# Second attention: value sums of two steps taken together in every second step, and the group transposes taking turns in the natural-score banks

## The chip, the cores and the metric

The kernel runs on one core of one Trainium2 chip. The metric is the device time of one execution in microseconds (us); lower is better. Engines: PE (TensorE; matmuls, and PEld, its weight loads), DVE (VectorE), ACT (ScalarE), POOL (GpSimd), SP (the engine that issues most DMAs). They run side by side and meet at semaphores.

## The reference, cut to what matters

Two transformer layers over 2048 tokens of 128 features. The change touches only the attention of the second layer: 16 heads of 8 features, softmax over all 2048 keys, with the residual added.

```python
def _L1_attn_ref(x, qkv_w, qkv_b, fc_w, fc_b):
    ...
    attn = jax.nn.softmax(jnp.einsum('bhqd,bhkd->bhqk', q, k) * SCALE, axis=-1)
    out = jnp.einsum('bhqk,bhkd->bhqd', attn, v)
    ...
    return jnp.einsum('bnd,ed->bne', out, fc_w) + fc_b + x
```

Before it run the first layer (a spectral attention with a convolution, then a dense FFN), after it a mixture of eight experts.

## The kernel before, in words

The order on each engine is written out by hand; semaphores join the engines.

**Steps.** The second attention takes queries in 4 blocks of 512 (`TB`) and heads in 4 groups of 4 (`HG`, `G4`). A step `s` is one block, one head group and one tile of 128 keys (`kt = s % 16`), so there are 4 x 4 x 16 = 256 steps; 16 steps with the same block and head group are called a group here. For its four heads a step makes four score tiles with keys on the partitions (`scores`, L828: 32 rows of the array each, so that matmuls of different heads can stand in the array side by side), ACT takes the exponential of each (L484) into `probs`, and PE sums `probs` with the values (`values`, L806: four float32 matmuls side by side, in two passes each) into bank 6 of PSUM. The values of step s-1 are summed in step s, between its second and third score tile.

**Maxima, ahead.** The softmax subtracts each query's maximum inside the matmul: two rows of `Qb` hold minus the maximum. So the scores are computed a second time, queries on the partitions, `LEAD` = 20 steps ahead (`nat`, L768: two tiles for heads 0 and 1, two for heads 2 and 3), and DVE reduces each pair of tiles (`maxima`, L1215, 1024 columns). `nat` fills banks 0 and 1 (pair 0) or 2 and 3 (pair 1).

**Once a group.** DVE forms minus the maximum (`minus_max`, from L1223), PE turns it (`max_rows`, L780), DVE copies it to `mT` (L1241), and SP writes it to rows of `Qb` by eight DMAs of one row each (L277); the first step of the next group waits for these (`mrow_in`). At the other end, when a group's 16 value sums are done, ACT copies bank 6 to `U` (L478), PE turns it (`turn_outputs`, L794), and DVE divides by the sum (`normalise`, L1248 and L1252). `max_rows` ends step kt = 13 (`rows_kt`), `turn_outputs` ends step kt = 2 (`turn_kt`).

**Banks.** Score tiles take banks 4, 5 and 7 in turn, so a score tile waits for the exponential of the tile three before it. Both transposes use bank 7; around them, bank 7 is lent and the scores have two banks (the loop that makes `score_bank`).

Of the kernel before, what the change touches and what calls it, by code (L numbers as in the profile page):

```python
# [19 lines left out]
P = 128  # L20
# [13 lines left out]
G4 = 4  # L34
# [4 lines left out]
LEAD = 20  # L39
# [24 lines left out]
x2_ready kq_ready kq_hi kq_done v_ready v_copied q_filled nat_ready nat_max m_step mT_ready  # L64
mT_copied first_filled mrow_in st_ready exp_done pv_ready u_copied uT_ready u_rcp o_norm oT_ready oT_copied fc_ready
# [4 lines left out]
def adaln_pair(nc, x_in, consts_in, mods_in, spectral_in, ffn_in, attn_in, moe_in, out):  # L70
    with ExitStack() as ctx:
# [80 lines left out]
        with l1:  # L152
# [5 lines left out]
            probs = sb("probs", [P, 8, 512], where=l1)  # L158
# [64 lines left out]
        turn_kt, rows_kt = 2, 13  # L223
        score_bank, order = [], [4, 5, 7]
        for n in range(64):
            lent = any(4 * kt + 3 <= n <= 4 * kt + 6 for kt in (turn_kt, rows_kt))
            b = next(b for b in order if not (lent and b == 7))
            order = [o for o in order if o != b] + [b]
            score_bank.append(b)

        def items_since(n):

            return next(d for d in range(1, 64) if score_bank[(n - d) % 64] == score_bank[n])

        def last_in_bank_7(kt):
            return max(n for n in range(4 * kt + 4) if score_bank[n] == 7)

# [23 lines left out]
        def _(sp):  # L263
# [8 lines left out]
            def put_max(qb, hg):  # L272
                sp.wait_ge(sem.mT_copied, 4 * qb + hg + 1)
                for part in range(2):
                    for g in range(G4):
                        row = 32 * g + 24 + part
                        sp.dma_start(Qb[row:row + 1, hg, :].bitcast(F32),  # L277
                                     mT[4 * part + g:4 * part + g + 1, :].bitcast(F32)) \
                          .then_inc(sem.mrow_in, 16)
            with sp.Fori(0, TB) as qb:  # L280
                for hg in range(HG):
                    put_max(qb, hg)
            out_tiles = out.rearrange("(t p) d -> p t d", p=P)
# [37 lines left out]
        def _(act):  # L321
# [149 lines left out]
            def exps(qb, s):  # L471
                for g in range(G4):
                    if s % 16 == 0 and g == 2 and not (isinstance(qb, int) and qb == 0 and s < 16):

                        grp = 4 * qb + s // 16
                        act.wait_ge(sem.pv_ready, 16 * grp)
                        act.wait_ge(sem.o_norm, grp)
                        act.activation(U[:, :], bank(6), ACT.Copy).then_inc(sem.u_copied, 1)  # L478
                    n = 256 * qb + 4 * s + g
                    if g == 0:  # L480
                        if due(64 * qb + s - 1):
                            act.wait_ge(sem.pv_ready, 64 * qb + s - 1)
                    act.wait_ge(sem.st_ready, n + 1)
                    act.activation(probs[:, 4 * (s % 2) + g, :], bank(score_bank[4 * (s % 16) + g]), ACT.Exp, scale=SCALE1) \  # L484
                       .then_inc(sem.exp_done, 1)
# [9 lines left out]
            act.wait_ge(sem.o_norm, 16)  # L495
# [60 lines left out]
        def _(pe):  # L556
# [198 lines left out]
            def nat(qb, k, pair):  # L755

                hg, qt, c = k // 16 % 4, k % 16 // 4, k % 4
                item = 64 * qb + k
# [5 lines left out]
                if due(2 * item + pair - 1):  # L764
                    pe.wait_ge(sem.nat_max, 2 * item + pair - 1)
                for g in (2 * pair, 2 * pair + 1):
                    rows = slice(32 * g, 32 * g + 32)
                    last = pe.matmul(bank(g), Qb[rows, hg, qt * P:qt * P + P], Ks[rows, hg, c * 512:c * 512 + 512],  # L768
                                     start=True, stop=True)
                last.then_inc(sem.nat_ready, 1)  # L770

            def max_rows(qb, grp):

                pe.wait_ge(sem.m_step, 4 * (4 * qb + grp + 1))
                if due(4 * qb + grp):
                    pe.wait_ge(sem.o_norm, 4 * qb + grp)

                    pe.wait_ge(sem.exp_done, 256 * qb + 64 * (grp - 1) + last_in_bank_7(rows_kt) + 1)
                for qt in range(4):
                    last = pe.transpose(ps[0:8, 7, qt * P:qt * P + P], m2[:, qt, :], ident)  # L780
                last.then_inc(sem.mT_ready, 1)

            def turn_outputs(qb, grp):

                pe.wait_ge(sem.u_copied, 4 * qb + grp)
                pe.wait_ge(sem.o_norm, 4 * qb + grp)
                pe.wait_ge(sem.mT_copied, 4 * qb + grp + 1 if not (isinstance(qb, int) and 4 * qb + grp == 16) else 16)

                if isinstance(qb, int) and 4 * qb + grp == 16:
                    pe.wait_ge(sem.exp_done, 1024)  # L790
                else:
                    pe.wait_ge(sem.exp_done, 256 * qb + 64 * grp + last_in_bank_7(turn_kt) + 1)
                for qt in range(4):
                    last = pe.transpose(ps[:, 7, qt * P:qt * P + P], U[:, qt * P:qt * P + P], ident)  # L794
                last.then_inc(sem.uT_ready, 1)

            def values(qb, s):
# [5 lines left out]
                for g in range(G4):  # L803
# [3 lines left out]
                                     probs[:, 4 * (s % 2) + g, :], start=(kt == 0), stop=(kt == 15))  # L807
                last.then_inc(sem.pv_ready, 1)

            def step(qb, s):  # L810
                hg, kt = s // 16 % 4, s % 16
                last_block = isinstance(qb, int) and qb == TB - 1
                if kt == 0:
                    pe.wait_ge(sem.mrow_in, 128 * (4 * qb + s // 16 + 1))
                first = isinstance(qb, int) and qb == 0 and s == 0

                def scores(g):
                    n = 4 * kt + g
# [659 lines left out]
```

## Time and profile before

| | us |
|---|---|
| median of 3 runs | 1500.83 (1490.15 to 1508.8) |
| profiled execution, device time | 1476.69 |
| its span, first to last instruction | 1474.9 |
| PE busy | 1254.3 (85% of the span) |
| DVE busy | 873.9 (59%) |
| ACT busy | 796.4 (54%) |

The span is cut to one execution. The granted TensorE clock is shown as a share of full speed: 1.00 is 2.4 GHz, 0.50 is 1.2 GHz; its mean over the span is 0.857. A matmul's busy time contains its way through the pipeline, so a busy PE need not be a full one.

### The profile page before, as it was taken

The page shows a single profiled execution, that of the slowest core. Times are in us where ns is not written, and L with a number is a line of the kernel's source. Part 1 is how long each engine was busy: PE and PEld are TensorE (multiplying, and loading weights), DVE is VectorE, ACT ScalarE, POOL GpSimd, SP SyncE. Part 2 cuts the span into 40 slices and gives each one's busy share as a digit, 9 for nine tenths or more (in the row PEclk, how much of TensorE's full clock was granted, in tenths as well). Part 3 has the DMA queues.
Part 4 walks back from the last instruction along what each step waited for, and adds up shares of the span by engine and source line. Part 5 has one row for each costly group of instructions (what it writes and reads, how often), then busy time and mean ns, then how long its engine had stood idle before and what let it go on. Part 6 is the DMA issues. An engine that isn't in the chain of part 4 may idle for free.

```text
span 1474.9 us, 19855 instructions
## 1 busy us (share of the span) xinstructions
PE 1254.3 (85%) x6846; PEld 614.1 (42%) x6846; DVE 873.9 (59%) x1244; ACT 796.4 (54%) x1423; POOL 18.0 (1%) x25
## 2 busy tenths in 40 slices
PE   4657998888898888888879888888888869999998
PEld 4435887332222222223222222322222137787877
DVE  4766433797777785688875878977870052222222
ACT  3435432425666675577764767766765554344342
POOL 0010000000000000000000000000000000000000
PEclk9878999896768895698985889988985579999999
DMA  8000000000000000000000000000000000000000
GB/s 333 1 1 0 0 0 1 0 0 1 2 1 1 2 2 3 1 2 1 2 2 2 1 1 2 1 2 1 1 1 1 0 0 1 8 1 8 0 7 7
DMA packets 9279, 14.82 MB, mean 10 GB/s; under 512 B 4320, under 2 KB 8544, under 8 KB 8672
## 3 DMA queue, kind: packets, MB, share of 16 engines
q1 hardware_dynamic: 8896, 10.84, 2.1%
q10 hardware_dynamic: 288, 2.76, 0.5%
q8 instruction: 53, 0.87, 0.2%
q14 instruction: 42, 0.34, 0.1%
HBM read 12.29 MB, written 1.05 MB: 9 GB/s over the span
## 4 chain that ended last, share of the span: by engine, by line
PE 65%; DVE 13%; ACT 11%; SPq 4%; issue 4%; DMA 2%; DVEq 0%; ACTq 0%
PE ps L806 19%; PE ps L828 17%; PE ps L935 8%; ACT probs L484 8%; DVE mx L1215 5%; PE ps L676 5%; PE ps L678 4%; PE ps L677 4%; SPq L277 4%; DMA Qb<-mT 2%; ACT eh L536 2%; PE ps L713 1%; PE ps L916 1%; PE ps L794 1%; DMA x<-x_in 1%
## 5 line engine op out<-in xcount | busy, mean ns | idle before, releaser
L1215 DVE TENSOR_REDUCE mx<-ps 128x2 f32<-128x1024 f32 x512 | 606.3, 1219 | 176.1 <-PE ps L768 172.2
L484 ACT ACTIVATE probs<-ps 128x512 f32<-128x512 f32 x1024 | 534.3, 599 | 312.1 <-PE ps L828 310.3
L828 PE MATMUL ps<-Qb,Ks 32*128 32x512 f32 x1024 | 365.5, 569 | 112.0 <-ACT probs L484 69.2
L828 PEld LDWEIGHTS ps<-Qb,Ks 32*128 32x128 f32 x1024 | 144.2, 217 | 504.5 <-ACT probs L484 346.8
L806 PE MATMUL ps<-probs,V 128*16 128x512 f32 x2048 | 348.5, 746 | 0.0
L768 PE MATMUL ps<-Ks,Qb 32*128 32x512 f32 x1024 | 259.3, 557 | 14.3 <-DVE mx L1215 8.3
L536 ACT ACTIVATE eh<-ps,MW 128x512 f32<-128x512 f32 x128 | 88.0, 688 | 95.3 <-PE ps L678 94.5
L768 PEld LDWEIGHTS ps<-Ks,Qb 32*128 32x128 f32 x1024 | 104.9, 214 | 54.1 <-DVE mx L1215 36.0
L935 PEld LDWEIGHTS ps<-MW,eh 128*128 128x128 f32 x1024 | 118.3, 192 | 2.6
L935 PE MATMUL ps<-MW,eh 128*128 128x128 f32 x1024 | 119.2, 275 | 0.0
L1358 DVE SCALAR_TENSOR_TENSOR acc<-ps,gate,acc 128x128 f32<-128x128 f32 x128 | 36.0, 345 | 129.3 <-PE ps L935 128.9
L806 PEld LDWEIGHTS ps<-probs,V 128*16 128x16 f32 x2048 | 40.9, 98 | 79.3 <-ACT probs L484 53.9
L676 PE MATMUL ps<-hT,ew 128*128 (+1 forms) x128 | 56.7, 443 | 2.9
L677 PE MATMUL ps<-hT,ew 128*128 (+1 forms) x128 | 50.4, 394 | 0.0
L678 PE MATMUL ps<-hT,ew 128*128 (+1 forms) x128 | 50.4, 393 | 0.0
L1248 DVE RECIPROCAL rden<-ps 128x16 f32<-128x16 f32 x16 | 4.0, 249 | 76.5 <-PE ps L794 76.5
L1170 DVE TENSOR_TENSOR act_b<-bf,act_b 128x512 fp32r<-128x512 f32 x16 | 11.1, 692 | 58.8 <-ACT bf L435 58.8
L742 PE MATMUL ps<-hT,AW 128*128 128x512 f32 x64 | 36.8, 674 | 1.0 <-ACT hT L337 1.0
L676 PEld LDWEIGHTS ps<-hT,ew 128*128 128x128 f32 x128 | 24.0, 188 | 26.7 <-ACT eh L536 21.6
L676 PE MATMUL ps<-act_a,h 128*128 128x512 f32 x64 | 25.2, 394 | 1.8 <-DVE act_a L1147 1.8
L678 PEld LDWEIGHTS ps<-hT,ew 128*128 128x128 f32 x128 | 24.0, 188 | 5.7
L441 ACT ACTIVATE act_c<-ps,FW 128x512 f32<-128x512 f32 x16 | 11.0, 686 | 27.5 <-PE ps L678 27.5
(214 smaller groups left out, 1014.7 us busy)
## 6 DMA issues: line engine op xcount, KB each, us to landing
MW<-moe_in SPq DMA_DIRECT2D x1, 4454.0 KB, 23.9
FW<-ffn_in SPq DMA_DIRECT2D x1, 2824.5 KB, 12.4
Qb<-mT SPq DMA_DIRECT2D x128, 2.0 KB, 1.7
SW<-spectral_in ACTq DMA_DIRECT2D x1, 1479.5 KB, 9.7
DW<-mods_in ACTq DMA_DIRECT2D x1, 1219.0 KB, 6.3
x<-x_in SPq DMA_DIRECT2D x4, 256.0 KB, 10.9
out<-x SPq DMA_DIRECT2D x4, 256.0 KB, 2.3
AW<-attn_in SPq DMA_DIRECT2D x1, 836.5 KB, 14.0
```

What stands on the lines that cost most here:

```text
L277: sp.dma_start(Qb[row:row + 1, hg, :].bitcast(F32), mT[4 * part + g:4 * part + g + 1, :].bitcast(F32)) \
L484: act.activation(probs[:, 4 * (s % 2) + g, :], bank(score_bank[4 * (s % 16) + g]), ACT.Exp, scale=SCALE1) \
L536: act.activation(eh[:, e % 2, fb, :], bank(fb % 2), ACT.Relu, bias=mw["eb1"][:, col:col + 1]).then_inc(sem.eh_copied, 1)
L676: pe.matmul(to, w[0], v[0], start=start, stop=False)
L677: pe.matmul(to, w[0], v[1], start=False, stop=False)
L678: return pe.matmul(to, w[1], v[0], start=False, stop=stop)
L742: pe.matmul(bank(4 + n % 4), aw[("kw1", "qw1")[kq]][:, hg * P:hg * P + P], hT[:, tb * 512:tb * 512 + 512], start=True, stop=True).then_inc ...
L768: last = pe.matmul(bank(g), Qb[rows, hg, qt * P:qt * P + P], Ks[rows, hg, c * 512:c * 512 + 512], start=True, stop=True)
L806: last = pe.matmul(ps[32 * g:32 * g + VW, 6, :], V[:, kt, col:col + VW], probs[:, 4 * (s % 2) + g, :], start=(kt == 0), stop=(kt == 15))
L828: pe.matmul(bank(score_bank[n]), Ks[rows, hg, kt * P:kt * P + P], Qb[rows, hg, :], start=True, stop=True).then_inc(sem.st_ready, 1)
L935: last = pe.matmul(ps[:, 2 + e % 2, qt * P:qt * P + P], eh[:, e % 2, fb, qt * P:qt * P + P], mw["ew2"][:, col:col + P], start=(fb == 0), s ...
L1215: dve.tensor_reduce(mx[:, k // 16 % 2, k % 16 // 4, k % 4, 2 * pair:2 * pair + 2], ps[:, 2 * pair:2 * pair + 2, :], AX, ALU.max) \
```

## The change

Value sums: odd steps sum the values of steps s-3 and s-2, one after the other; even steps sum none. `probs` grows from 8 to 16 tiles. The transposes leave bank 7: natural-score pairs, `max_rows` and `turn_outputs` form one sequence (`turns`) whose entries use banks 0 and 1 or 2 and 3 by turns, each waiting until the entry two before it has been read (`bank_read`). Score tiles then have banks 4, 5 and 7 always. `LEAD` is 21, `rows_kt` is 12, and the maximum's rows are written by two DMAs of four rows each.

```diff
-LEAD = 20
+LEAD = 21
...
-            probs = sb("probs", [P, 8, 512], where=l1)
+            probs = sb("probs", [P, 16, 512], where=l1)
...
+        score_bank = [(4, 5, 7)[n % 3] for n in range(255)] + [5]
+        turn_kt, rows_kt = 2, 12
...
+        for s in range(256):
+            if 0 < s <= 256 - LEAD:
+                turns.append(("nat", s - 1 + LEAD, 1))
+            if s < 256 - LEAD:
+                turns.append(("nat", s + LEAD, 0))
+            if s % 16 == turn_kt and s > 16:
+                turns.append(("turn", s // 16))
+            if s % 16 == rows_kt and s < 240:
+                turns.append(("rows", s // 16 + 1))
...
+                    sp.dma_start(Qb[24 + part:P:32, hg, :].bitcast(F32), mT[4 * part:4 * part + 4, :].bitcast(F32)) \
+                      .then_inc(sem.mrow_in, 16)
...
-                    if s % 16 == 0 and g == 2 and not (isinstance(qb, int) and qb == 0 and s < 16):
+                    if s % 16 == 1 and g == 2 and not (isinstance(qb, int) and qb == 0 and s < 16):
...
-                            act.wait_ge(sem.pv_ready, 64 * qb + s - 1)
+                        if due(64 * qb + s - 3):
+                            act.wait_ge(sem.pv_ready, 64 * qb + s - 3)
...
+                at = turn(qb, "nat", k, pair)
+                if due(at - 1):
+                    pe.wait_ge(sem.bank_read, at - 1)
...
+                pe.wait_ge(sem.bank_read, turn(qb, "rows", grp) - 1)
...
+                pe.wait_ge(sem.bank_read, turn(qb, "turn", grp) - 1)
...
                 scores(1)
-                if not first:
-                    values(qb, s - 1)
+                if s % 2 and not (first_block and s < 3):
+                    values(qb, s - 3)
+                    values(qb, s - 2)
                 scores(2)
...
             for s in range(4, 64):
                 step(TB - 1, s)
+            values(TB - 1, 62)
             values(TB - 1, 63)
```

On PE, inside the loop over the blocks, an ordinary step before (L828 the step's own scores, L768 natural scores, L806 values) reads:

```order
L806 MATMUL ps<-probs,V 16x512 x3
L804 REGISTER_ALU
L806 MATMUL ps<-probs,V 16x512
L828 MATMUL ps<-Qb,Ks 128x512
L765 ISA
L768 MATMUL ps<-Ks,Qb 128x512 x2
L821 REGISTER_ALU
L828 MATMUL ps<-Qb,Ks 128x512
L821 REGISTER_ALU
L828 MATMUL ps<-Qb,Ks 128x512
L768 MATMUL ps<-Ks,Qb 128x512 x2
L821 REGISTER_ALU
```

The same place after the change, where scores are L830, natural scores L785 and values L814:

```order
L814 MATMUL ps<-probs,V 16x512 x8
L828 REGISTER_ALU
L830 MATMUL ps<-Qb,Ks 128x512
L782 REGISTER_ALU
L785 MATMUL ps<-Ks,Qb 128x512 x2
L828 REGISTER_ALU
L830 MATMUL ps<-Qb,Ks 128x512
L828 REGISTER_ALU
L830 MATMUL ps<-Qb,Ks 128x512
L782 REGISTER_ALU
L785 MATMUL ps<-Ks,Qb 128x512 x2
L828 REGISTER_ALU
```

One block of eight value matmuls now stands where two blocks of four stood. Eight score tiles and four natural pairs follow it in one stretch; the rest of that stretch, up to the next block, repeats these rows.

On PE at the end of step kt = 12 after the change, the transposes of the maxima (L794 there) stand between a natural pair and the next step's:

```order
L785 MATMUL ps<-Ks,Qb 128x512 x2
L828 REGISTER_ALU
L830 MATMUL ps<-Qb,Ks 128x512
L791 REGISTER_ALU
L792 REGISTER_ALU
L794 MATMUL ps<-CW,m 8x128 x4
L828 REGISTER_ALU
L830 MATMUL ps<-Qb,Ks 128x512
L782 REGISTER_ALU
L785 MATMUL ps<-Ks,Qb 128x512 x2
L828 REGISTER_ALU
L830 MATMUL ps<-Qb,Ks 128x512
```

Before, they (L780) ended step kt = 13, in bank 7, which no natural pair uses:

```order
L768 MATMUL ps<-Ks,Qb 128x512 x2
L821 REGISTER_ALU
L828 MATMUL ps<-Qb,Ks 128x512
L774 REGISTER_ALU
L778 REGISTER_ALU
L780 MATMUL ps<-CW,m 8x128 x4
L821 REGISTER_ALU
L828 MATMUL ps<-Qb,Ks 128x512
```

The transposes moved one step earlier, and they and the natural pair behind them now wait for DVE's reading of the shared banks.

## Rows read from the trace of the kernel before

**Rows 1.** The page: the chain that ended last, by engine.

```profile
PE 65%; DVE 13%; ACT 11%; SPq 4%; issue 4%; DMA 2%; DVEq 0%; ACTq 0%
```

**Rows 2.** Stretches: length; busy us (count) of PE, PEld, DVE, ACT, POOL; granted clock.

```profile
547.10:613.90 66.80, 58.89 (x264) 15.65 (x264) 39.75 (x39) 34.13 (x65) 0.62 (x1) 0.55 0.01 2
823.50:869.00 45.50, 37.78 (x267) 13.51 (x267) 39.44 (x39) 33.85 (x65) 0.62 (x1) 1.00 0.01 2
340.00:1116.00 776.00, 663.56 (x3934) 212.26 (x3934) 584.39 (x576) 509.07 (x974) 7.39 (x12) 0.82 0.01 1
1116.00:1183.00 67.00, 57.00 (x204) 12.50 (x202) 0.55 (x2) 34.04 (x65) 0.00 (x0) 0.50 0.00 0
```

**Rows 3.** Timeline, a step at full clock: start, length, engine, line, what, idle before.

```profile
684.83 0.50 PE L828 MATMUL ps<-Qb,Ks 32*128 32x512 f32 x1
...
685.36 2.06 ACT L484 ACTIVATE probs<-ps 128x512 f32<-128x512 f32 x4 [0.57 <-PE ps L828]
685.41 2.36 DVE L1215 TENSOR_REDUCE mx<-ps 128x2 f32<-128x1024 f32 x2 [0.28 <-PE ps L768]
...
686.01 0.50 PE L828 MATMUL ps<-Qb,Ks 32*128 32x512 f32 x1 [0.34 <-ACT probs L484]
...
686.44 1.09 PE L806 MATMUL ps<-probs,V 128*16 128x512 f32 x8
686.88 0.65 PE L806 MATMUL ps<-probs,V 128*16 128x512 f32 x4
687.46 0.50 PE L828 MATMUL ps<-Qb,Ks 32*128 32x512 f32 x1
```

**Rows 4.** Timeline, a step at half clock.

```profile
607.91 0.79 PE L828 MATMUL ps<-Qb,Ks 32*128 32x512 f32 x1
608.73 2.07 ACT L484 ACTIVATE probs<-ps 128x512 f32<-128x512 f32 x4 [1.48 <-PE ps L828]
609.38 0.79 PE L828 MATMUL ps<-Qb,Ks 32*128 32x512 f32 x1 [0.25 <-ACT probs L484]
610.10 1.91 PE L806 MATMUL ps<-probs,V 128*16 128x512 f32 x8
610.93 1.08 PE L806 MATMUL ps<-probs,V 128*16 128x512 f32 x4
611.94 0.79 PE L828 MATMUL ps<-Qb,Ks 32*128 32x512 f32 x1
```

**Rows 5.** Timeline, the first two steps, where no value sum stands yet.

```profile
340.89 3.05 ACT L484 ACTIVATE probs<-ps 128x512 f32<-128x512 f32 x6 [24.08 <-PE ps L828]
```

**Rows 6.** End of a group: timeline; then a wait, us in total, times, longest.

```profile
698.33 0.26 DVE L1223 TENSOR_REDUCE mn<-mx 128x16 f32<-128x64 f32 x1
699.37 2.36 DVE L1215 TENSOR_REDUCE mx<-ps 128x2 f32<-128x1024 f32 x2
703.47 4.92 SPq L277 DMA_DIRECT2D Qb<-mT  x8
PE ps L828 <- DMA Qb<-mT: 36.5, 14, 3.6
```

**Rows 7.** Timeline of DVE behind the outputs' transposes.

```profile
719.59 0.25 DVE L1248 RECIPROCAL rden<-ps 128x16 f32<-128x16 f32 x1
720.19 3.69 DVE L1215 TENSOR_REDUCE mx<-ps 128x2 f32<-128x1024 f32 x3
```

**Rows 8.** Granted clock by stretch, columns as in rows 2.

```profile
709.60:713.20 3.60, 3.55 (x19) 1.04 (x19) 1.24 (x2) 1.74 (x4) 0.00 (x0) 0.53 0.00 0
1101.90:1105.60 3.70, 2.68 (x18) 0.73 (x14) 1.29 (x5) 2.57 (x6) 0.00 (x0) 1.00 0.00 0
1105.60:1108.00 2.40, 1.99 (x10) 0.81 (x14) 0.68 (x1) 0.92 (x3) 0.00 (x0) 0.52 0.00 0
668.80:672.10 3.30, 3.30 (x15) 0.89 (x15) 1.62 (x3) 1.34 (x4) 0.00 (x0) 0.50 0.00 0
672.10:680.00 7.90, 7.38 (x55) 2.75 (x53) 7.22 (x8) 5.96 (x12) 0.00 (x0) 0.99 0.01 2
```

More of the change, by code:

```diff
@@ L219, in spectrum, with score, turn, turn_bank @@
             return ps[:, b, 0:4 * 2 * M].rearrange("p (c r f) -> p r c f", r=2, f=M)
[L223 to L229, printed above, removed]
-        def items_since(n):
-            return next(d for d in range(1, 64) if score_bank[(n - d) % 64] == score_bank[n])
-        def last_in_bank_7(kt):
-            return max(n for n in range(4 * kt + 4) if score_bank[n] == 7)
+        score_bank = [(4, 5, 7)[n % 3] for n in range(255)] + [5]
+        turn_kt, rows_kt = 2, 12
+        turns = [("nat", k, pair) for k in range(17) for pair in range(2)] + [("rows", 0)] \
+            + [("nat", k, pair) for k in range(17, LEAD) for pair in range(2)]
+        for s in range(256):
[7 more added lines that the diff above has]
+                turns.append(("rows", s // 16 + 1))
+        turns.append(("turn", 16))
+        turn_at = {t: i for i, t in enumerate(turns)}
+        A_BLOCK = 2 * 64 + 2 * HG
+        def score(n):
+            return bank(score_bank[n % 256])
+        def items_since(n):
+            return next(d for d in range(1, 256) if score_bank[(n - d) % 256] == score_bank[n % 256])
+        def turn(qb, what, i, *pair):
+            if isinstance(qb, int):
+                return turn_at[(what, (64 if pair else HG) * qb + i) + pair]
+            return A_BLOCK * (qb - 1) + turn_at[(what, (64 if pair else HG) + i) + pair]
+        def turn_bank(qb, what, i, *pair):
+            at = turn(qb if isinstance(qb, int) else 1, what, i, *pair)
+            return 2 * (at % 2)
         stacks = [(0, 0, tb) for tb in range(TB)] + [(1, 0, 0)] + [(0, 1, tb) for tb in range(TB)] \
@@ L272, in put_max @@
             def put_max(qb, hg):
[L273 removed]
+                sp.wait_ge(sem.bank_read, turn(qb, "rows", hg) + 1)
                 for part in range(2):
[L275 to L280, printed above, removed]
+                    sp.dma_start(Qb[24 + part:P:32, hg, :].bitcast(F32), mT[4 * part:4 * part + 4, :].bitcast(F32)) \
+                      .then_inc(sem.mrow_in, 16)
+            for hg in range(HG):
+                put_max(0, hg)
+            with sp.Fori(1, TB - 1) as qb:
                 for hg in range(HG):
                     put_max(qb, hg)
+            for hg in range(HG):
+                put_max(TB - 1, hg)
             out_tiles = out.rearrange("(t p) d -> p t d", p=P)
@@ L1264, in step @@
                     copy_max_rows(qb, grp + 1)
-                if ahead:
-                    maxima(qb, s + LEAD, (1,))
-                if kt == rows_kt - 2 and not (last_block and grp == 3):
-                    minus_max(qb, grp + 1)
             for n in range(early):
@@ L1273, in _ @@
                 for half in range(2):
-                    maxima(0, k, (half,))
+                    maxima(0, k, half)
                     some_stacks, some_values = between(2 * k + half)
@@ L1280, in _ @@
             minus_max(0, 0)
-            maxima(0, 16)
+            for pair in range(2):
+                maxima(0, 16, pair)
             copy_max_rows(0, 0)
             dve.wait_ge(sem.v_copied, NT // 2)
-            dve.memset(bank(6), 0.0).then_inc(sem.o_norm, 1)
+            dve.memset(bank(6), 0.0).then_inc(sem.u_zero, 1)
             for k in range(17, LEAD):
-                maxima(0, k)
+                for pair in range(2):
+                    maxima(0, k, pair)
             for s in range(4):
```

112 lines of the change are left out of this document (46 added, 66 removed).

## The prediction, made before the changed kernel was run

> **What bounds the kernel now.** I read the page's chain first: PE holds 65% of it, DVE 13%, ACT 11% [rows 1]. A share over the whole span hides the stages, so next came the stretches. The 256 steps run from 340 to 1183 us. The first 15 groups take 776 us, 51.7 each, at a mean granted clock of 0.82; since the clock knows two levels (2.4 and 1.2 GHz), (1 - 0.82) / 0.5 = 36% of that time is at half clock. One group ran wholly at full clock in 45.5 us, one almost wholly at half in 66.8, and the last group, all at half, took 67 [rows 2]. So two things set the time: the step's own chain at either clock, and how much of the time the clock is down.
>
> The timeline shows the chain. At full clock a step is 687.46 - 684.83 = 2.63 us [rows 3]. Its links: a score tile starts, and 0.53 later ACT begins its exponential (685.36); this takes 0.60, since four in a row take 2.06 and start 0.49 apart; 0.05 later (686.01) PE may use the freed bank for the score tile three further on; 0.43 later (686.44) the value sums start; after 1.02 (687.46) comes the next score tile. 0.53 + 0.60 + 0.05 + 0.43 + 1.02 = 2.63. DVE needs 2.36 of it and waits 0.28, ACT waits 0.57: neither binds. At half clock the same links are 0.82, 0.60, 0.05, 0.72 and 1.84, in all 4.03 [rows 4].
>
> **The change, term by term.** *A pair of steps.* In the new order the stretch between two value blocks holds eight score tiles. The first after a block is number n, the last before the next block is n + 7, and with three banks that one needs the bank of n + 4: five exponentials must pass, not one. ACT's cadence stays 0.49, as where no value sum stands between: six take 3.05 [rows 5]. So a pair at full clock is 0.53 + 4 x 0.49 + 0.60 + 0.05 + 0.43 + the block. The block's four passes: two now take 1.02, a pass 0.44 (686.44 to 686.88) [rows 3], so 1.02 + 0.88 = 1.90. The sum is 5.47 against 2 x 2.63 = 5.27: the pair gets 0.2 slower. At half clock a pass is 0.83 (610.10 to 610.93) [rows 4], the block 1.84 + 1.66 = 3.50, the pair 0.82 + 1.96 + 0.60 + 0.05 + 0.72 + 3.50 = 7.65 against 8.06: 0.4 faster. What is saved is one drain behind the values and one bank handover; what is paid is ACT's rate, which the shorter stretch hid. DVE's four maxima take 4 x 1.22 = 4.88 of a pair at the most and stay hidden at 5.47.
>
> *Group transposes.* They now stand in the sequence of natural pairs and wait for DVE. In a pair that begins at 0, the two maxima before them end near 1.8 and 2.95 (the first begins 0.58 after the score tile, two take 2.36 [rows 3]), the third near 4.1. The natural pair behind the transposes must wait for that third one instead of the second, and the score tile before the value block stands behind it in PE's queue: 4.13 instead of 3.12, 1.0 us. For the maxima's rows DVE also begins late, because `minus_max` (698.33 to 699.37, 1.04 us) [rows 6] is longer than the 0.8 that DVE has left at the end of a pair: 1.25 us in all. DVE's division behind the outputs' transposes (0.60, from 719.59 to 720.19) [rows 7] lies beside the value block of 1.90; without that cover it would cost its 0.60. Together 2.25 us a group. Bounds: 0 if the natural pair turns out not to be last, 3.9 if the copy and the division (0.6 to 1.0) came on top. ACT's copy of bank 6 and the number of instructions of the other kinds stay.
>
> *The maximum's rows.* PE waited 36.5 us for their DMAs, 14 times; eight issues take 4.92, one about 0.6 [rows 6]. With two, and a step earlier, the last lands about 6 x 0.6 + 2.6 = 6 us earlier, against waits of 2.6 on average and 3.6 at most. This wait goes. Nothing else is late there: the next thing that step needs is its bank.
>
> So a group is 8 x 5.47 + 2.25 = 46.0 at full clock (45.5 before: the wait removed is spent again on the pairs and the transposes), and 8 x 7.65 + 2.25 = 63.5 at half (67). The last group: 61.2 + 1.0 + 1.7 for the value sums of step 62, which now stand behind the last score tile: 63.9, so -3.
>
> *The clock* decides. Before, it fell at the wait for the rows: 0.53 in the stretch behind it [rows 8]. That cause goes. But it also fell at 1105.6 with no such wait: in the 3.7 us before, the natural scores had just ended, and PE ran 18 instructions, eight of them value passes, against 267 in 45.5 us, 5.9 a microsecond, in the steady group [rows 2, 8]. The new order makes stretches that are thinner than that: between two value blocks lie 0.53 + 1.96 + 0.60 + 0.05 + 0.43 = 3.6 us with 16 small matmuls and no value pass, and 4.8 us where the maxima's rows are turned. I expect the clock to fall there in most groups. It comes back when PE is dense, as in the 3.3 us with the outputs' transposes after which it is 0.99 [rows 8]; the long value block at half clock (3.50) should help it back sooner. From the end of kt = 12 to the next group's kt = 2 lie six steps; I take five at half clock, 5 x 3.8 = 19 us of 51, or 37% of the time. On this the Trainium skill has a rule, under "TensorE: Matmul & The Clock Gate", section "A second HAM failure mode: psum-queue depth-cycling": a PE that idles briefly and often between groups of matmuls can swing between the two clocks. It speaks against the change; the fall at 1105.6 agrees. By that rule alone the sum would be that of the second rival below, by the rows it is the one that follows.
>
> *Sum.* With 37% of the time at half, a group is 1 / (0.63 / 46.0 + 0.37 / 63.5) = 51.2 (the same rule gives 51.4 for before, from 45.5 and 67 at 36%; measured 51.7). 15 x (51.2 - 51.7) = -7.5, and -3: 1476.7 - 10.5 = **1466 us**. The sum starts from the profiled execution (device time 1476.69, span 1474.9). The runs shown of before lie higher, median 1500.83; I put that down to more time at half clock and add nothing, since my 37% is not taken from that one execution.
>
> **Rivals.** *The clock holds* (under 15% at half): the wait for the rows was what brought it down, and that is gone. For it: a whole group at 1.00 [rows 2]. Against: the fall at 1105.6. 0 to 15% gives 46.0 to 48.0 a group, 1388 to 1418 us. *The clock stays down* (over 55%), which ends slower: the stretches without values, in every pair, bring it down again soon after each return, as one group before stayed at 0.55 throughout [rows 2]. At 70% a group is 57.0 and the time 1553; it passes 1531 at 63%. Against it: the denser block at half clock. *The pair shrinks to DVE's time*, 4.88: if PE could run scores further ahead. For it: ACT waits 0.57 a step now. Against: the three banks. It gives 8 x 4.88 + 2.25 = 41.3 at full clock, 47.4 a group at 37%, and 1409 us.
>
> **How the numbers follow.** Forecast (15 to 55% at half, 1418 to 1511): 0.58. Clock holds: 0.15. Clock stays down: 0.22. Shorter pairs: 0.05. The range 1395 to 1525 leaves out a quarter of the second, about 0.04, and of the third what lies above 60%, about 0.15. A measurement of this kernel can tell about 2% from no change: 1471 and 1531. Below 1471 lie over half of the forecast's stretch (0.33), the second case and the last: 0.53. Above 1531 lies 0.14. The rest, 0.33, is within 2%.
>
> **What would show it.** In the changed profile: pairs of 5.4 to 5.5 us at full clock and 7.6 to 7.7 at half; no wait for the rows' DMAs; about 1 us more in the pairs that hold transposes; PE waiting for DVE's maxima there; a clock of 0.75 to 0.9 over the 15 groups, with its falls behind kt = 12 and its returns near kt = 2. It is wrong if pairs are at 5.0 or under, if the mean clock is over 0.93 or under 0.72, or if the first steps of a group still wait.

## The result and the profile after

The changed kernel takes 1579.34 us (median of 10 runs, 1568.44 to 1580.36), the kernel before 1491.51 (10 runs, 1478.86 to 1508.8). The ratio is 1.058, 95% interval 1.055 to 1.062: **5.8% slower**, where 1466 and a range of 1395 to 1525 had been forecast. Ratios, here and below, compare those executions of each kernel that lie within 1.5% of its fastest, so a ratio need not be that of the two medians. The profiled execution of the changed kernel took 1579.87 us (span 1578.1, clock 0.802), against the 1476.69 of before.

Its chain, by engine, to be read beside [rows 1]:

```profile
PE 76%; DVE 12%; ACT 8%; issue 3%; DMA 1%; SPq 0%; DVEq 0%; ACTq 0%
```

SPq has gone from 4% to nothing and DMA from 2% to 1%: the wait for the maximum's rows [rows 6] is away, and no wait of PE for `Qb<-mT` is left. But PE has gone from 65% to 76% of a longer span.

For all comparisons below I cut the second attention at the copies of bank 6 into `U`, one for each group: from the first copy to the 15th are 14 whole groups, and from there to the 16th is the last one. Stretches of the kernel before and of the changed one (length; busy us and count of PE, PEld, DVE, ACT, POOL; granted clock; DMA share; GB/s):

```profile
392.10:1118.30 726.20, 621.65 (x3683) 198.00 (x3683) 544.12 (x538) 475.77 (x910) 6.78 (x11) 0.82 0.01 1
1118.30:1183.50 65.20, 55.19 (x194) 12.22 (x194) 0.55 (x2) 32.95 (x63) 0.00 (x0) 0.50 0.00 1
```

```profile
412.40:1231.70 819.30, 759.47 (x3675) 250.35 (x3675) 533.57 (x534) 464.46 (x911) 6.74 (x11) 0.73 0.00 1
1231.70:1286.60 54.90, 50.14 (x190) 14.35 (x190) 0.55 (x2) 30.10 (x59) 0.00 (x0) 0.65 0.00 1
```

A group went from 51.9 us (726.20 / 14) to 58.5 (819.30 / 14), with nearly as many instructions and 138 us more of busy PE, while the clock fell from 0.82 to 0.73. The whole difference of the two spans, 103.2, is 20.3 ahead of the first copy, 93.1 in the 14 groups and -10.3 in the last (the copies between groups stand a step later now, so the first and the last of these say less).

Where it goes inside a group, the timeline of PE shows. A pair of steps of the changed kernel (L830 scores, L814 value sums; start, length):

```profile
536.64 0.50 PE L830 MATMUL ps<-Qb,Ks 32*128 32x512 f32 x1
...
537.83 0.98 PE L830 MATMUL ps<-Qb,Ks 32*128 32x512 f32 x2 [0.45 <-ACT probs L502]
...
539.78 0.76 PE L830 MATMUL ps<-Qb,Ks 32*128 32x512 f32 x1
540.47 3.27 PE L814 MATMUL ps<-probs,V 128*16 128x512 f32 x16
543.67 0.49 PE L830 MATMUL ps<-Qb,Ks 32*128 32x512 f32 x1
```

The score tile that opens the pair takes 0.50, the one ahead of the value sums 0.76, the one after them 0.49: full clock, half clock, full clock. The granted clock of this pair and the next says the same:

```profile
536.40:539.80 3.40, 2.95 (x20) 1.39 (x16) 2.58 (x3) 2.62 (x6) 0.00 (x0) 0.99 0.00 0
539.80:543.20 3.40, 3.40 (x19) 0.72 (x19) 2.04 (x2) 1.40 (x3) 0.00 (x0) 0.51 0.01 2
543.30:546.60 3.30, 2.86 (x17) 1.21 (x13) 2.36 (x3) 2.40 (x5) 0.00 (x0) 1.00 0.00 0
546.70:550.00 3.30, 3.30 (x16) 0.88 (x19) 2.16 (x2) 1.53 (x4) 0.00 (x0) 0.50 0.03 5
```

So the clock does not fall once in a group; **it falls at the end of the value-free stretch of nearly every pair and comes back at the end of the value block**, and nearly all of the block runs at half clock: 543.67 - 540.47 = 3.20 us. The pair, from one 0.50 or 0.49 score tile to the next, takes 7.03. Counted in the timeline, 111 of the 112 value blocks of the 14 groups take over 2.5 us. One pair escapes, wholly at full clock:

```profile
633.09 0.49 PE L830 MATMUL ps<-Qb,Ks 32*128 32x512 f32 x1
...
636.65 1.91 PE L814 MATMUL ps<-probs,V 128*16 128x512 f32 x16
638.50 0.49 PE L830 MATMUL ps<-Qb,Ks 32*128 32x512 f32 x1
```

It takes 638.50 - 633.09 = 5.41 us, its block 1.85. With 8 pairs of 7.03 and the forecast's 2.25 us for the transposes a group is 58.5, the measured mean. (The other pairs without a transpose run from 6.1 to 7.7 us; their mean is 7.05.)

PE's waits that answer to [rows 6] (us in total, times, longest):

```profile
PE ps L830 <- ACT probs L502: 56.8, 131, 2.5
...
PE ps L785 <- DVE mx L1219: 8.0, 26, 0.9
...
PE ps L794 <- DVE mx L1219: 6.6, 15, 1.6
PE ps L802 <- DVE mx L1219: 4.8, 14, 0.4
```

The new waits, at both transposes (L794, L802), hold 11.4 us in all. They can't be the 103.2.

**The theory after the result.** T: pairing leaves a stretch of 3.6 us in which PE runs only matmuls of 32 rows and waits for exponentials; in it the clock falls, and the block of values behind it pays. Rival A: the transposes in the natural-score banks, and PE's waits for DVE, cost it. Rival B: five exponentials to a pair cost it, at any clock.

### The profile page after: what moved, and what is told of

Its sections match the earlier page's. It is cut to its first block, busy times and chain, and to the rows that moved or that the text cites. A ratio compares the mean times of both kernels' runs of the same rounds, so it can differ in the third digit from the quotient of the medians.

```text
span 1578.1 us, 19915 instructions
## 1 busy us (share of the span) xinstructions
PE 1413.6 (90%) x6846; PEld 680.3 (43%) x6846; DVE 866.8 (55%) x1244; ACT 783.2 (50%) x1423; POOL 18.0 (1%) x25
## 3 DMA queue, kind: packets, MB, share of 16 engines
HBM read 12.29 MB, written 1.05 MB: 8 GB/s over the span
## 4 chain that ended last, share of the span: by engine, by line
PE 76%; DVE 12%; ACT 8%; issue 3%; DMA 1%; SPq 0%; DVEq 0%; ACTq 0%
PE ps L814 26%; PE ps L830 18%; PE ps L939 7%; DVE mx L1219 6%; PE ps L785 5%; PE ps L693 5%; ACT probs L502 4%; PE ps L695 4%; PE ps L694 4%; ACT eh L553 1%; PE ps L759 1%; PE ps L730 1%; PE ps L794 1%; PE ps L920 1%; DMA x<-x_in 1%
## 5 line engine op out<-in xcount | busy, mean ns | idle before, releaser
L1219 DVE TENSOR_REDUCE mx<-ps 128x2 f32<-128x1024 f32 x512 | 596.1, 1218 | 278.0 <-PE ps L785 271.5
L502 ACT ACTIVATE probs<-ps 128x512 f32<-128x512 f32 x1024 | 521.4, 617 | 397.8 <-PE ps L830 391.0
L830 PE MATMUL ps<-Qb,Ks 32*128 32x512 f32 x1024 | 449.8, 570 | 56.8 <-ACT probs L502 56.8
L814 PE MATMUL ps<-probs,V 128*16 128x512 f32 x2048 | 412.4, 949 | 0.0
L830 PEld LDWEIGHTS ps<-Qb,Ks 32*128 32x128 f32 x1024 | 175.7, 214 | 404.0 <-ACT probs L502 204.2
L785 PE MATMUL ps<-Ks,Qb 32*128 32x512 f32 x1024 | 272.8, 569 | 13.3 <-DVE mx L1219 8.0
L814 PEld LDWEIGHTS ps<-probs,V 128*16 128x16 f32 x2048 | 61.1, 123 | 203.5 <-issue 104.1
L785 PEld LDWEIGHTS ps<-Ks,Qb 32*128 32x128 f32 x1024 | 104.5, 222 | 63.4 <-DVE mx L1219 49.2
L694 PE MATMUL ps<-hT,ew 128*128 (+1 forms) x128 | 50.5, 394 | 0.0
L1174 DVE TENSOR_TENSOR act_b<-bf,act_b 128x512 fp32r<-128x512 f32 x16 | 11.1, 692 | 58.8 <-ACT bf L455 58.8
L683 PE MATMUL ps<-CW,z 128*128 128x128 f32 x48 | 12.6, 435 | 15.9 <-DVE z L991 15.9
```

The source lines that it names most:

```text
L502: act.activation(probs[:, 4 * (s % 4) + g, :], score(n), ACT.Exp, scale=SCALE1) \
L694: pe.matmul(to, w[0], v[1], start=False, stop=False)
L785: last = pe.matmul(bank(turn_bank(qb, "nat", k, pair) + g % 2), Qb[rows, hg, qt * P:qt * P + P], Ks[rows, hg, c * 512:c * 512 + 512], star ...
L814: last = pe.matmul(ps[32 * g:32 * g + VW, 6, :], V[:, kt, col:col + VW], probs[:, 4 * (s % 4) + g, :], start=(kt == 0), stop=(kt == 15))
L830: pe.matmul(score(n), Ks[rows, hg, kt * P:kt * P + P], Qb[rows, hg, :], start=True, stop=True).then_inc(sem.st_ready, 1)
L1219: dve.tensor_reduce(mx[:, k // 16 % 2, k % 16 // 4, k % 4, 2 * pair:2 * pair + 2], ps[:, at:at + 2, :], AX, ALU.max).then_inc(sem.bank_rea ...
```

## The experiments

### Undo the pairing, or do it alone

`e1_single`: the changed kernel, with the value sums of one step in each step.

```diff
-                if s % 2 and not (first_block and s < 3):
-                    values(qb, s - 3)
+                if not (first_block and s < 2):
                     values(qb, s - 2)
```

> The changed kernel, with the value sums taken one step at a time again: every step holds one block of 16 value matmuls, of the step two before, where the changed kernel has none in even steps and two in odd ones. All else of the change stays (maxima in the natural-score banks, outputs' and maximum's transposes there, two DMAs for the rows, 16 tiles of exponentials). Clock theory (T): taking two value blocks together leaves a stretch of 8 score matmuls and 8 natural-score matmuls at whose end the clock falls, so every double block runs at half clock; with the blocks apart the clock holds for most of a group, and there is no wait for the rows: mean clock over 0.85 in the second attention, groups of 44 to 49 us, 1380 to 1440 us in all. Rival A (the transposes in the natural-score banks and PE's waits for DVE's maxima cost it): it stays at 1500 or more, groups over 54 us. Rival B (only the bare chain of five exponentials to a pair costs it, at any clock): about 1490 to 1520 with the clock as low as before, 0.82 or less.

Measured: 1389.85 us (1386.49 to 1392.61, 4 runs), ratio to the kernel before 0.938 (0.929 to 0.947). Its stretches, a step of its PE, and PE's waits for the maxima:

```profile
413.10:1037.90 624.80, 544.78 (x3675) 187.09 (x3675) 541.09 (x535) 474.88 (x910) 6.78 (x11) 0.98 0.01 2
1037.90:1097.60 59.70, 50.84 (x190) 11.37 (x190) 0.55 (x2) 30.81 (x59) 0.00 (x0) 0.51 0.00 1
```

```profile
639.81 1.05 PE L814 MATMUL ps<-probs,V 128*16 128x512 f32 x8
640.79 0.50 PE L830 MATMUL ps<-Qb,Ks 32*128 32x512 f32 x1
...
642.39 1.05 PE L814 MATMUL ps<-probs,V 128*16 128x512 f32 x8
```

```profile
PE ps L785 <- DVE mx L1218: 12.8, 40, 0.9
PE ps L794 <- DVE mx L1218: 9.1, 14, 1.6
```

A group takes 44.6 us at a clock of 0.98, with the same 3675 PE instructions as in the changed kernel. The stretch without values is 642.39 - 640.79 = 1.6 us. The transposes in the natural-score banks are still there, and so are PE's waits for DVE's maxima: 21.9 us here, 19.4 at L785, L794 and L802 in the changed kernel. So rival A falls.

`e2_pairs_alone`: the kernel before, with the pairing and its 16 tiles of exponentials, and nothing else of the change.

```diff
 ...
-                if not first:
-                    values(qb, s - 1)
+                if s % 2 and not (isinstance(qb, int) and qb == 0 and s < 3):
+                    values(qb, s - 3)
+                    values(qb, s - 2)
 ...
```

> The kernel before, with the pairing alone: value sums of two steps together in every odd step, 16 tiles of exponentials, the copy of the sums one step later. Bank 7 stays lent to the transposes, the maximum's rows go by eight DMAs, 20 natural-score tiles ahead. Clock theory (T): pairs of 6.9 to 7.0 us with the clock at full over the even step and at half over the value block, as in the changed kernel, mean clock 0.70 to 0.76; 1560 to 1620 us, since the wait for the eight DMAs of rows may stay too. Rival A (the transposes in the natural-score banks cost it, the pairing does not): 1500 or less. Rival B (the longer chain at any clock): 1490 to 1540, with the clock at 0.82 or so.

Measured: 1579.99 us (1578.4 to 1581.69, 4 runs), ratio 1.067 (1.057 to 1.077), the time of the whole change. Its 14 groups, and its waits for the rows:

```profile
410.80:1231.60 820.80, 726.13 (x3679) 241.40 (x3679) 538.03 (x536) 465.93 (x911) 6.78 (x11) 0.76 0.01 1
```

```profile
PE ps L828 <- DMA Qb<-mT: 15.7, 7, 3.3
```

58.6 us a group: the pairing by itself is enough for all of the loss. From e1 to the changed kernel it costs 189 us, from the kernel before, which loses part of its clock already, to e2 some 90.

`e4_two_dmas`: the kernel before, with the maximum's rows brought by two DMAs in place of eight.

```diff
-                    for g in range(G4):
-                        row = 32 * g + 24 + part
-                        sp.dma_start(Qb[row:row + 1, hg, :].bitcast(F32), ...
+                    sp.dma_start(Qb[24 + part:P:32, hg, :].bitcast(F32), mT[4 * part:4 * part + 4, :].bitcast(F32)) \
 ...
```

> The kernel before, with the maximum's rows brought by two DMAs of four rows in place of eight of one row (the part of the change that should remove the wait of 36.5 us in 14 pieces). My prediction's price of that wait: 2.6 us a group over 14 groups. Clock theory (T): a wait of PE is also a place where the clock falls in the kernel before, so more than the 36.5 us may come back: 1400 to 1460 us. If the wait is worth itself alone: 1450 to 1460. If the rows then come no earlier, since what they wait for is the same: 1485 to 1495.

Measured: 1409.29 us (1388.35 to 1412.28, 4 runs), ratio 0.944 (0.928 to 0.959). Its 14 groups:

```profile
408.50:1054.70 646.20, 557.08 (x3683) 190.12 (x3683) 543.99 (x539) 474.01 (x910) 6.78 (x11) 0.93 0.01 2
```

The wait for the rows is gone from its waits. A group takes 46.2 us, 5.7 less than before, where the wait itself was 36.5 / 14 = 2.6: the rest came with the clock, 0.82 to 0.93. So one small part of the change brings nearly all that e1 has. What e1 has besides (the natural-score banks, 21 tiles ahead, the moved order, values summed two steps behind) shows no gain that can be told from noise: 1409 and 1390 differ by 1.4%, and the two intervals overlap. What clock it still loses is lost behind another stop: twice, where the loop over the blocks turns, PE stands for 2.7 us that nothing else accounts for, and the 60 us around it run at 0.66.

```profile
551.02 0.49 PE L825 MATMUL ps<-Qb,Ks 32*128 32x512 f32 x1 [2.73 <-issue]
```

```profile
540.00:600.00 60.00, 52.07 (x267) 14.50 (x264) 39.81 (x39) 33.77 (x66) 0.62 (x1) 0.66 0.01 2
```

### Fill the stretch

`e3_scores_twice`: the changed kernel with each score matmul issued twice, the second into the same bank.

```diff
+                    pe.matmul(score(n), Ks[rows, hg, kt * P:kt * P + P], Qb[rows, hg, :], start=True, stop=True)
                     pe.matmul(score(n), Ks[rows, hg, kt * P:kt * P + P], Qb[rows, hg, :],
                               start=True, stop=True).then_inc(sem.st_ready, 1)
```

> The changed kernel with every score matmul issued twice, one behind the other into the same bank: 1024 more matmuls of 128x512 in the second attention, the output is the same. A step has 8 score matmuls in place of 4, each pair 8 more. Clock theory (T): the stretch between two value blocks is fuller, the clock does not fall there; pairs take 5.6 to 6.0 us at full clock, groups 46 to 50 us, mean clock over 0.85: 1410 to 1480 us, so faster than the changed kernel though it does more work. Rivals A and B (waits for DVE, or a longer chain): the added matmuls lie on the chain or beside it, none shortens anything: 1580 us or more, up to 1580 + 16 x 8 x 8 x 0.22 = 1805 if all of them are on the path.

Measured: 1588.97 us (1584.43 to 1594.25, 4 runs), ratio 1.072 (1.061 to 1.083). T's forecast of the time was missed. Its 14 groups, a value block at full clock, then the two parts of a pair in which the clock fell:

```profile
414.30:1237.00 822.70, 765.59 (x4571) 317.29 (x4574) 533.36 (x534) 470.67 (x911) 6.75 (x11) 0.81 0.01 1
```

```profile
640.28 1.91 PE L814 MATMUL ps<-probs,V 128*16 128x512 f32 x16
```

```profile
700.20:704.30 4.10, 3.65 (x28) 2.14 (x24) 3.34 (x3) 3.38 (x7) 0.61 (x1) 0.96 0.00 0
704.30:707.60 3.30, 3.30 (x17) 0.49 (x16) 1.28 (x2) 0.71 (x2) 0.00 (x0) 0.53 0.00 0
```

The stretch of this pair holds 28 PE instructions in 4.1 us where it held 20 in 3.4, and the clock still falls at its end: the value block that follows runs at 0.53. But not every pair loses it: 71 of the 112 blocks take over 2.5 us, 111 in the changed kernel, and the clock of the groups is 0.81 in place of 0.73. So the filling did hold the clock in a part of the pairs, and the time does not show it, since the added matmuls lengthen a pair at full clock too, from 5.41 to 5.87 us (732.04 to 737.91 in this trace). Whether matmuls over all 128 rows do better than these of 32, which use a quarter of the array's rows, the next two kernels test.

`e6_fill2` and `e7_fill4`: the changed kernel with matmuls over all 128 rows, 2 or 4 in each even step, ahead of the natural scores and into the bank that these then overwrite.

```diff
 ...
+                for i in range(fill):
+                    pe.matmul(bank(turn_bank(qb, "nat", k, pair) + i % 2), Qb[:, hg, qt * P:qt * P + P],
+                              Ks[:, hg, c * 512:c * 512 + 512], start=True, stop=True)
                 for g in (2 * pair, 2 * pair + 1):
 ...
```

> The changed kernel with 2 more matmuls in each even step, one ahead of each pair of natural scores, into the bank that these then write: all 128 rows of Q and K, 128x512, the output is the same. (Doubling the scores did not hold the clock: those matmuls use 32 rows each.) Clock theory (T): full-array matmuls in the stretch without values keep the clock from falling in part or all of the pairs; a pair at full clock is 5.41 us in the changed kernel's trace, with up to 2 x 0.21 more: 5.4 to 5.9 us, groups 45 to 50 us, clock over 0.85, 1400 to 1480 us: faster by 100 us or more while it does 480 matmuls more. If 2 are too few, some pairs hold and some do not: 1500 to 1570. Rivals (the pairs cost it by their chain or by waits, not by the clock): 1580 to 1580 + 15 x 8 x 0.42 = 1630.

> As the one with 2 more matmuls in each even step, but with 4 (two ahead of each pair of natural scores). Clock theory (T): the clock holds in nearly all pairs, over 0.92 in the second attention; pairs 5.6 to 6.3 us at full clock, groups 46 to 53 us, 1420 to 1510 us; if 2 held it already, this one is slower than that one by up to 15 x 8 x 0.42 = 50 us. Rivals (chain or waits, not the clock): slower than the changed kernel, 1600 to 1680.

Measured: with 2, 1464.86 us (1451.36 to 1499.34, 10 runs), ratio 0.990 (0.986 to 0.994); with 4, 1425.65 (1421.55 to 1433.9, 4 runs), ratio 0.966 (0.960 to 0.972). The 14 groups of each, then a pair of the one with 4:

```profile
409.60:1138.00 728.40, 713.07 (x3893) 256.57 (x3893) 541.92 (x534) 475.95 (x910) 6.75 (x11) 0.87 0.01 2
```

```profile
408.80:1085.60 676.80, 658.75 (x4111) 255.11 (x4111) 550.95 (x535) 475.83 (x910) 6.79 (x11) 0.98 0.01 2
```

```profile
643.15 1.91 PE L817 MATMUL ps<-probs,V 128*16 128x512 f32 x16
644.99 0.49 PE L833 MATMUL ps<-Qb,Ks 32*128 32x512 f32 x1
...
648.64 1.91 PE L817 MATMUL ps<-probs,V 128*16 128x512 f32 x16
```

Work of no use for the result makes the changed kernel 114 and 154 us *faster*, and more of it more so. With 4 the clock is 0.98, 8 of the 112 blocks take over 2.5 us, and a pair is 648.64 - 643.15 = 5.49 us; with 2 some pairs hold and some do not (43 blocks over 2.5 us, a clock of 0.87, and a spread of 48 us between executions). That settles that the loss goes through the clock. It leaves little of rival B: the pair's chain at full clock is 5.4 to 5.5, two steps of e1 are 5.2, and 8 x 15 x 0.25 is 30 us of the 189.

### Shorten the stretch

`e9_apart`: the changed kernel, still with two value blocks in the odd step, but the newer step's block behind the fourth score.

```diff
                     values(qb, s - 3)
-                    values(qb, s - 2)
                 scores(2)
 ...
                 scores(3)
+                if s % 2 and not (first_block and s < 3):
+                    values(qb, s - 2)
```

> The changed kernel with the two value blocks of an odd step set apart within it: the older step's after the second score as now, the newer step's after the fourth. The stretch without values is then 6 scores and 6 or 8 natural scores long in place of 8 and 8. Clock theory (T): the clock falls later or not in every pair: between the changed kernel and the one with a block in every step, 1430 to 1560 us, mean clock 0.76 to 0.92. If the length of the stretch does not matter, only that the two blocks stand in one step: 1570 to 1590.

Measured: 1397.08 us (1379.85 to 1403.73, 4 runs), 182 us under the changed kernel and below what T expected. Not for its clock: 0.907 over the span lies within T's 0.76 to 0.92. What T had not counted on is a shorter pair. The kernel before had a median of 1477.98 (13 runs) beside it. The 14 groups, a pair, and a fall of the clock (L794 turns the maximum's rows at kt = 12):

```profile
392.20:1046.50 654.30, 599.42 (x3671) 202.72 (x3671) 541.66 (x534) 472.49 (x910) 6.78 (x11) 0.90 0.01 2
```

```profile
641.52 1.05 PE L814 MATMUL ps<-probs,V 128*16 128x512 f32 x8
...
643.92 0.50 PE L830 MATMUL ps<-Qb,Ks 32*128 32x512 f32 x1
643.92 0.50 PE L785 MATMUL ps<-Ks,Qb 32*128 32x512 f32 x2
...
646.51 1.05 PE L814 MATMUL ps<-probs,V 128*16 128x512 f32 x8
...
888.18 0.50 PE L785 MATMUL ps<-Ks,Qb 32*128 32x512 f32 x2 [0.66 <-DVE mx L1220]
...
889.31 0.60 PE L794 MATMUL ps<-CW,m 128*8 128x128 f32 x4 [0.56 <-DVE mx L1220]
...
891.25 1.91 PE L814 MATMUL ps<-probs,V 128*16 128x512 f32 x8
```

The longest stretch without values in an ordinary pair is now 646.51 - 643.92 = 2.6 us and the pair 646.51 - 641.52 = 4.99, shorter than two single steps (5.2) and than a pair of the changed kernel at full clock (5.41). The clock mostly holds: 44 of 224 blocks take over 1.2 us instead of 1.05. In the 14 groups each such run of blocks begins behind one of the two transposes, as here behind those of the maximum's rows, where PE waited 0.66 and 0.56 for DVE, or, once each, where the loop over the blocks turns and where the natural scores end; none begins in an ordinary pair. So what costs is not that two blocks share a step, but that they stand side by side.

`e10_apart_fill1` and `e11_apart_fill2` put the two findings together: e9 with one or two full-array matmuls in each even step, as in e6, and in both four in each of the last 19 steps, as in e8 below.

> The changed kernel with the two value blocks set apart within the odd step, one full-array matmul more ahead of the first natural scores of each even step, and four more full-array matmuls in each of the last 19 steps, which have no natural scores. A pair with its blocks apart at full clock took 4.99 us in the trace of the kernel that only sets them apart, whose clock is still half in parts (0.907 over the span, 1380 to 1404 us). Clock theory (T): the added matmuls hold the clock there too: pairs 5.0 to 5.2 us, groups 41 to 45 us, clock over 0.94, 1335 to 1385 us, under every kernel so far. Rival (the added matmuls cost what they take, one is too little to hold the clock): 1397 to 1425.

> As the one with one more full-array matmul in each even step, but with two (one ahead of each pair of natural scores). Clock theory (T): clock over 0.95; pairs 5.0 to 5.4 us, groups 42 to 46 us, 1345 to 1400 us; if one held the clock already, this one is the slower of the two by up to 15 x 8 x 0.21 = 25 us. Rival (the added matmuls cost what they take): 1410 to 1450.

Measured: 1547.11 us (1532.65 to 1555.89, 6 runs), ratio 1.053 (1.045 to 1.062), and 1512.97 (1485.11 to 1545.11, 7 runs), ratio 1.015 (1.005 to 1.025). T's forecasts and the rivals' missed for both, and both kernels are over 100 us slower than e9. The 14 groups of e10, those of e11, and a pair of e10 (L784 is the added matmul):

```profile
410.70:1207.70 797.00, 744.31 (x3800) 229.58 (x3800) 539.01 (x534) 486.37 (x910) 6.78 (x11) 0.79 0.01 1
```

```profile
406.30:1160.70 754.40, 744.61 (x3909) 239.88 (x3909) 538.39 (x534) 495.74 (x910) 6.75 (x11) 0.86 0.01 1
```

```profile
642.67 0.50 PE L840 MATMUL ps<-Qb,Ks 32*128 32x512 f32 x1
643.10 0.50 PE L784 MATMUL ps<-Ks,Qb 128*128 128x512 f32 x1
643.53 0.50 PE L788 MATMUL ps<-Ks,Qb 32*128 32x512 f32 x2
...
645.86 1.05 PE L824 MATMUL ps<-probs,V 128*16 128x512 f32 x8
...
651.46 1.05 PE L824 MATMUL ps<-probs,V 128*16 128x512 f32 x8
```

Even at full clock a pair of e10 takes 651.46 - 645.86 = 5.60 us, 0.6 more than in e9, for one added matmul. It starts 0.43 after the score tile ahead of it, and the natural scores 0.43 after it; in e9 the natural scores start in the same hundredth of a microsecond as a score tile, and in e7 two added matmuls, one behind the other, take 0.73 together, so that the second starts about 0.23 after the first. The Trainium skill says under "TensorEngine Tiling (Array Packing)", section "Tiling Modes", that a change of the tiling mode drains the engine; the 0.43 on both sides agree. So the filling makes the stretch longer, 645.86 - 642.67 = 3.2 us instead of 2.6, and the clock falls more often (0.79, 0.86) than without it (0.90): 124 and 70 of 224 blocks take over 1.2 us, 44 in e9. That the longer stretch is what brings it down is the likely reading; no run sets it apart from the added matmuls themselves. In e7 four of them, two and two, filled time in which PE waited for exponentials anyway (56.8 us of such waits in the changed kernel, 10.5 in e7).

### The last group

In e1 the last group, whose steps have no natural scores left, takes 59.7 us at 0.51. `e8_single_filled` is e1 with four full-array matmuls in each of its last 19 steps, into banks that are free there.

```diff
 ...
+            def fill(qb, hg, kt):
+                if 16 * hg + kt == 66 - LEAD:
+                    pe.wait_ge(sem.bank_read, turn(qb, "rows", 3) + 1)
+                for i in range(2):
+                    pe.matmul(bank(turn_bank(qb, "rows", 3) + i), Ks[:, hg, kt * P:kt * P + P], Qb[:, hg, :],
+                              start=True, stop=True)
 ...
```

> The kernel with value sums of one step at a time and all else of the change (1390 us), with four more full-array matmuls, 128x512, in each of the last 19 steps, where no natural scores are left: into a pair of the natural-score banks that is free there. In that kernel's trace the last group takes 59.7 us at a clock of 0.51, the groups before it 44.6 us at 0.98. Clock theory (T): the clock holds in the last group too, which then takes 43 to 50 us: 1373 to 1382. Rival: the last group is slow for another reason than the clock, or the added matmuls lie on the path at either clock (19 x 4 x 0.21 to 0.43 us): 1390 to 1422.

Measured: 1402.06 us (1376.84 to 1472.29, 4 runs), ratio 0.951 (0.940 to 0.962): no gain over e1 in the median. Its last group:

```profile
1029.40:1083.80 54.40, 54.35 (x248) 19.37 (x248) 0.55 (x2) 33.69 (x59) 0.00 (x0) 1.00 0.00 1
```

The clock is 1.00, as T says, but the group takes 54.4 us, not 43 to 50: PE is busy for all of it (54.35). With no exponentials to wait for, the added matmuls and each change between them and the rest lie on the path. Since the spread was wide, e1 and this kernel ran once more, together.

> The kernel with value sums one step at a time and all else of the change, once more (1386 to 1393 us when it ran first), beside the one with added matmuls in the last steps, on the same chip. If its clock holds as reliably as in the first runs: 1380 to 1400 in nearly every execution. If the wide spread of the filled kernel (1377 to 1472) lies in the groups that both have alike: some executions over 1410 here too.

> The kernel with the added matmuls in the last 19 steps, once more (1376.84 in the profiled execution, median 1402 of four). Clock theory (T): the last group takes 43 to 50 us in place of 59.7, so it is 10 to 17 us under the kernel without them in executions in which the groups before run alike. Rival: no gain in the median, since its other groups lose their clock more often.

Measured: 1393.53 us (1380.78 to 1414.19, 8 runs), ratio 0.948 (0.941 to 0.956), and 1391.95 (1372.83 to 1413.3, 6 runs), ratio 0.943 (0.929 to 0.957). The last groups take 59.8 and 54.5 us, so the 5 us are real there; but executions of either kernel differ by 30 to 40 us (one of the filled kernel by more) in how often the clock falls in the groups before, and a gain of 5 can't be told from that. Inconclusive in the time; of the two, e1 is the simpler one to keep.

The last group also shows the other side of the pairing. With no natural scores left, e1, which spreads its blocks evenly, stays at half clock there (0.51, 59.7 us); the changed kernel has the same instructions in it, paired, at 0.65 in 54.9 us, and e9 0.69 in 50.5. What holds the clock in the groups before does not hold it here.

Stretch without values in an ordinary pair at full clock, what is added to it, and what the 14 groups did, in one table (clock and group from the profiled execution, median from all):

| kernel | us without values | added in it | clock | us a group | median us |
|---|---|---|---|---|---|
| e1 (and again) | 1.6 | none | 0.98 (0.92) | 44.6 (46.2) | 1390 (1394) |
| e9 | 2.6 | none | 0.90 | 46.7 | 1397 |
| changed | 3.6 | none | 0.73 | 58.5 | 1579 |
| e3 | 4.0 | 8 of 32 rows | 0.81 | 58.8 | 1589 |
| e10 | 3.2 | 1 of 128 rows | 0.79 | 56.9 | 1547 |
| e11 | 3.2 | 2 of 128 rows | 0.86 | 53.9 | 1513 |
| e6 | 3.6 | 2 of 128 rows | 0.87 | 52.0 | 1465 |
| e7 | 3.7 | 4 of 128 rows | 0.98 | 48.3 | 1426 |

In these kernels, without filling, the clock is lower where the stretch is longer; at about one length (changed, e6, e7), it is higher with more full-array work in the stretch. The last group of e1, at 0.51 with a block in every step, shows that the stretch without values alone does not decide. What exactly the chip weighs stays open.

## Why the prediction was wrong, step by step

**The chain at full clock: right.** A pair was put at 5.47 us and its block at 1.90; the one pair at full clock in the changed kernel took 5.41 and 1.85, the pairs of e7 5.49. That the pairing saves nothing at full clock also holds: e1 has 2 x 2.6 = 5.2.

**The transposes: right in size.** Counted in the timeline, a stretch without values that holds a transpose is 4.9 us long, where the others are 3.8 (leaving out the two at which the loop over the blocks turns): 2.2 us a group, as forecast. PE does wait for DVE's maxima there (11.4 us at L794 and L802).

**The rows' DMAs: right that the wait goes, wrong about what it is worth.** The prediction let its 2.6 us a group go and kept the share of time at half clock where it was. e4 shows 5.7 us a group and 81 us in the whole time: the wait had also been what brought the clock down, as the prediction itself had read in [rows 8], and with it gone the clock goes to 0.93.

**The clock: the step that failed.** The prediction said that the stretch without values would let the clock fall "in most groups", once, behind kt = 12, with a return near the next kt = 2, and took five steps of 16, 37% of the time, at half clock. What it had written down about the stretch (3.6 us, 16 small matmuls, no value pass, thinner than what had gone before the fall at 1105.6) is true of *every* pair, eight times a group, and it applied it once a group. The measured share is (1 - 0.73) / 0.5 = 54%, and the falls stand in 111 of 112 pairs, not only in the one behind kt = 12. The return was judged rightly, a dense value block does bring the clock back; but it comes at the end of the block, after which the next stretch takes it away again.

**The mixing of two group times: what followed from that step, and the larger part of the error.** With 54% put into the prediction's own formula a group would be 1 / (0.46 / 46.0 + 0.54 / 63.5) = 54.0 us, and the time about 1508, still inside its range. Measured are 58.5, because the half clock did not fall on an average of the work. It fell on the value block, which grows from 1.85 to 3.20, while the stretch at full clock, which is mostly ACT's rate, would have lost little by it. The prediction's own links, put together that way, come out right: a stretch of 3.57 at full clock and a block of 3.50 at half make a pair of 7.07, a group of 8 x 7.07 + 2.25 = 58.8, and 1476.7 + 15 x (58.8 - 51.7) - 3 = 1580 us. (By a little luck: the measured stretch is longer, 3.83, and the block shorter, 3.20.) For the same reason its own sign for the clock, wrong under 0.72, did not trip at 0.73.

**The last group: mis-sized.** It was put at half clock throughout, 3 us faster; it ran at 0.65 and was 10.3 us shorter, of which a step is the later cut.

**The rivals.** "The clock stays down" is the side on which it ended, with 0.14 for slower by over 2%; its price of 1553 at 70% came near by luck, since the clock does not stay down but swings with the pair. The Trainium skill's rule, in "TensorE: Matmul & The Clock Gate", section "A second HAM failure mode: psum-queue depth-cycling", names that swing between the two clocks, and the rows agree as to the swing: 0.99, 0.51, 1.00, 0.50 in four stretches of 3.3 to 3.4 us. It had been given the place of a rival, with the fall at 1105.6 as its only row. "The clock holds" is what the change would have had without its pairing (e1: 0.98). "Shorter pairs" came only with the blocks set apart (e9: 4.99).

## What to carry to other kernels

Where a kernel runs near a fall of TensorE's clock, gathering the matmuls over all 128 rows into one long block can cost much more than it saves, since the clock falls in the stretch between the blocks and the block then pays. Spread evenly they held it in the 14 groups (e1, 0.98), but not in the last one (0.51), so look at the granted clock inside one period of the loop, stage by stage, and not only in its mean. A fall that is read at one place in a trace should be asked of every place that looks the same, and its price counted there on the work that follows it. A wait of 2.6 us can be worth twice its length if the clock falls behind it, so the cheap part of a change should be measured alone.

## What the hardware showed that was not expected

- The clock can swing in step with a kernel's own loop, down and up once in nearly every 7.0 us pair for 800 us, with PE busy 93% of the time in the records (759.47 of 819.30); the longest wait of PE in the pair shown is 0.45 us.
- Matmuls of 32 rows held it less well than those of 128: with 8 more of 32 rows in a stretch 71 of 112 value blocks were still slow (e3), with 2 of 128 rows 43 (e6), with 4 of them 8 (e7).
- One full-array matmul between matmuls of 32 rows stands 0.43 us from its neighbours on either side and costs 0.6 us of a pair (e10).
- The changed kernel, whose clock swings in nearly every pair, repeats to 12 us over ten runs; some kernels with a higher mean clock vary by more, 24 (e9), 33 (e1, the second time) and 48 us (e6), and some do not (e7, 12 over four). That falls not bound to the loop come more or less often would explain it; no run shows it.
